# Rotation pairs exchanged by DMA, and a reordered passage from attention to the experts

## What was changed

1. Rotation of every attention unit but the first of a layer: VectorE multiplies the biased bank by the sine into `turn` and by the cosine into the tile, both in place of partition; SyncE copies `turn` to `swapped` by two transfers inside SBUF, odd rows to even ones and back (2 x 128 KB); GpSimd subtracts. ScalarE adds the bias only for the first three units. In FFN0 the weight transfers are interleaved with the exchanges on the same queue.
2. Passage: the ring of gated tiles starts in the memory of the probabilities, and GpSimd makes the first ten high parts without waiting for the last output product. The Gelu table is loaded before the last probabilities are copied; two Gelus run inside the attention loop; the gates are transposed and spread earlier; residual work of GpSimd moves behind the first high parts.
3. The second sequence's router no longer uses Exp among the Gelus: ScalarE computes t = tanh(x/4), and four steps of VectorE make ((1 + t) / (1 - t)) squared, which is e to the x.

```diff
-BY_ACT = {FFN0: (3, 4, 6, 8, 10), FFN1: tuple(range(4, UNITS, 2))}
...
-LAST_PAIR, POST_Z, POST_ROUTER = OUT_AT + 1, UNITS, UNITS + 1
+LAST_PAIR, POST_Z, POST_ROUTER = OUT_AT + 1, UNITS - 1, UNITS
...
-ROUTE_Z, ROUTE_LOGITS, ROUTE_GT = 3, 6, 20
-ROUTE_LOW, ROUTE_GT_OUT = 8, 25
-ROUTE_STEPS = {11 + i: i for i in range(3)}
-ROUTE_STEPS.update({15 + i: 3 + i for i in range(9)})
-ROUTE_EXP_AFTER = 17
+ROUTE_Z, ROUTE_LOGITS, ROUTE_GT = 3, 6, 23
+ROUTE_LOW, ROUTE_GT_OUT = 8, 28
+ROUTE_STEPS = {10 + i: i for i in range(3)}
+ROUTE_POWERS = {14 + i: i for i in range(4)}
+ROUTE_STEPS.update({18 + i: 3 + i for i in range(9)})
+ROUTE_TANH_AFTER = 16
+EARLY = 10
+IN_G, IN_TAIL = 6, 2
+FIRST_RESIDUAL_AFTER = {3 + 2 * i: i for i in range(4)}
+SPREAD_FIRST = 6
...
-        gated_hi = [gated[:, 2 * k, :] for k in range(PAIRS)]
-        gated_lo = [gated[:, 2 * k + 1, :] for k in range(PAIRS)]
+        in_ring = lambda e: (e - IN_G) % PAIRS
+        gated_hi = lambda e: gated[:, 2 * in_ring(e), :]
+        gated_lo = lambda e: gated[:, 2 * in_ring(e) + 1, :]
...
-            return layer != RET and (u < QKS or u in BY_ACT[layer])
+            return layer != RET and u < QKS
...
-        high_by_act = lambda e: e % 4 != 3
-        low_by_pool = lambda e: e > 3 and e % 3 == 1
+        high_by_act = lambda e: e >= EARLY and e % 4 != 3
+        low_by_pool = lambda e: e >= EARLY and e % 3 == 1
...
+            def swap_pairs(layer, u):
+
+                sp.wait_ge(qk_mul.sem, qk_mul.at(layer, u + 1))
+                if u >= 2:
+                    sp.wait_ge(qk_rot.sem, qk_rot.at(layer, u - 1))
+                for odd in range(2):
+                    sp.dma_start(swap_tile[u % 2][odd::2, :], turn_tile[u % 2][1 - odd::2, :]).then_inc(s_swapped[u % 2], 16)
...
+            for c in range(SLOTS):
+                stream(c)
+            for u in range(1, UNITS):
+                swap_pairs(FFN0, u)
+                for c in {UNITS - 2: (12, 13), UNITS - 1: (14, 15)}.get(u, (u + 2,)):
+                    if SLOTS <= c < (12 if u < UNITS - 2 else len(STREAM)):
+                        stream(c)
...
+            for u in range(1, UNITS):
+                swap_pairs(FFN1, u)
...
+                if by_dma(layer, u):
+                    pool.wait_ge(qk_cos.sem, qk_cos.at(layer, u + 1))
+                    pool.wait_ge(*swapped_by_dma(layer, u))
+                    pool.tensor_tensor(dst, dst, swapped, ALU.subtract).then_inc(qk_rot.sem, 1)
+                    return
...
-                pool.wait_ge(o_acc.sem, o_acc.at(layer, CB))
+                pool.wait_ge(pt.sem, pt.at(layer, UNITS))
                 for e in range(ALL_ITEMS):
+                    if e == IN_G:
+                        pool.wait_ge(o_acc.sem, o_acc.at(layer, CB))
                     if not high_by_act(e):
                         high_part(layer, e)
+                    if e in FIRST_RESIDUAL_AFTER:
+                        residual(layer, 0, FIRST_RESIDUAL_AFTER[e])
...
+            def router_tanh(layer):
+                w = slots_of[1]
+                act.wait_ge(lg_sub.sem, lg_sub.at(layer, 2))
+                act.activation(ex[:, w, :], lg[:, w, :], ACT.Tanh, scale=0.25).then_inc(lg_exp.sem, 1)
...
+                    if u == UNITS:
+                        probabilities_out(layer, UNITS - 2)
                     if u == UNITS + 1:
-                        router_exp(layer, 0)
+                        router_exp(layer)
+                        fetch_gelu()
+                        probabilities_out(layer, UNITS - 1)
...
+                    if u == POST_Z:
+                        high_part(layer, 1, 0, col("g2"))
+                        probabilities_out(layer, UNITS - LAG)
...
+                    if u == UNITS + 2:
+                        for e in range(IN_TAIL):
+                            hidden(layer, e)
+                        if layer == FFN0:
+                            high_weights(STREAM[-1])
...
+                    if u == POST_ROUTER + 1:
+                        expert_in(layer, 0)
+                    if u == POST_ROUTER + 2:
+                        if layer == FFN0:
+                            for wait in last_lows(REW1):
+                                pe.wait_ge(*wait)
+                        pe.wait_ge(lg_sub.sem, lg_sub.at(layer, 1))
+                        expert_in(layer, 1)
                 context(layer, UNITS - 1)
-                if layer == FFN0:
-                    for wait in last_lows(SMALL_WEIGHTS + STREAM):
-                        pe.wait_ge(*wait)
-                expert_in(layer, 0)
-                pe.wait_ge(lg_sub.sem, lg_sub.at(layer, 1))
-                expert_in(layer, 1)
+                gates_transposed(layer, 0)
+                expert_in(layer, 2)
                 pe.wait_ge(c_out.sem, c_out.at(layer, UNITS - 1))
                 output(layer, 1, HP - 2, HP - 1)
-                expert_in(layer, 2)
-                gates_transposed(layer, 0)
+                spread(layer, 1)
+                spread(layer, 2)
                 pe.wait_ge(c_out.sem, c_out.at(layer, UNITS))
                 output(layer, 1, HP - 1, HP)
                 expert_in(layer, 3)
-                spread(layer, 1)
-                spread(layer, 2)
                 for e in range(4, AHEAD):
                     expert_in(layer, e)
+                    if e - 1 < SPREAD_FIRST:
+                        spread(layer, e - 1)
+                if layer == FFN0:
+                    for wait in last_lows(STREAM):
+                        pe.wait_ge(*wait)
...
+                turn = turn_tile[u % 2]
+                if by_dma(layer, u) and u >= 3:
+                    dve.wait_ge(*swapped_by_dma(layer, u - 2))
                 if not by_act(layer, u):
 
                     hp = unit(u)[1]
-                    ps, tile, swapped = two(qk_ps(layer, u)), two(tile), two(swapped)
+                    ps = two(qk_ps(layer, u))
                     dve.wait_ge(qk_acc.sem, qk_acc.at(layer, u + 1))
-                    dve.stream_shuffle(swap_tile[u % 2], qk_ps(layer, u), swap).then_inc(qk_swap.sem, 1)
-                    for c, bias in enumerate((qbh[:, hp:hp + 1], col("kb", hp))):
-                        last = dve.scalar_tensor_tensor(out=tile[:, c, :], in0=ps[:, c, :], scalar=bias, in1=cosT[:, :],
-                                                        op0=ALU.add, op1=ALU.mult)
-                    last.then_inc(qk_read_dve.sem, 1)
-                    dve.wait_ge(qk_swap.sem, qk_swap.at(layer, u + 1))
-                    for c, bias in enumerate((qbh[:, HP + hp:HP + hp + 1], col("kbs", hp))):
-                        last = dve.scalar_tensor_tensor(out=swapped[:, c, :], in0=swapped[:, c, :], scalar=bias, in1=sinT[:, :],
-                                                        op0=ALU.add, op1=ALU.mult)
-                    last.then_inc(qk_mul.sem, 1)
+                    for dst, by in ((turn, sinT), (tile, cosT)):
+                        for c, bias in enumerate((qbh[:, hp:hp + 1], col("kb", hp))):
+                            last = dve.scalar_tensor_tensor(out=two(dst)[:, c, :], in0=ps[:, c, :], scalar=bias, in1=by[:, :],
+                                                            op0=ALU.add, op1=ALU.mult)
+                        last.then_inc((qk_mul if by is sinT else qk_cos).sem, 1)
+                elif by_dma(layer, u):
+                    dve.wait_ge(*qk_read(layer, u))
+                    dve.tensor_tensor(two(turn), two(tile), table(sinT), ALU.mult).then_inc(qk_mul.sem, 1)
+                    dve.tensor_tensor(two(tile), two(tile), table(cosT), ALU.mult).then_inc(qk_cos.sem, 1)
...
+            def power_step(layer, i):
+
+                e_, d = ex[:, slots_of[1], :], lg[:, slots_of[1], :]
+                if i == 0:
+                    dve.wait_ge(lg_exp.sem, lg_exp.at(layer, 2))
+                    dve.tensor_scalar(d, e_, -1.0, 1.0, ALU.mult, ALU.add).then_inc(pw_step.sem, 1)
+                else:
+                    dve.wait_ge(pw_step.sem, pw_step.at(layer, i))
+                    if i == 1:
+                        dve.reciprocal(d, d).then_inc(pw_step.sem, 1)
+                    elif i == 2:
+                        dve.scalar_tensor_tensor(out=e_, in0=e_, scalar=1.0, in1=d, op0=ALU.add, op1=ALU.mult)\
+                            .then_inc(pw_step.sem, 1)
+                    else:
+                        dve.tensor_tensor(e_, e_, e_, ALU.mult).then_inc(pw_step.sem, 1)
```

More of the change, by code:

```diff
@@ L245, in build @@
         two = lambda ap: ap.rearrange("p (c s) -> p c s", c=2)
-        qk_tile, swap_tile = e_tile[0:QKS], e_tile[QKS:QKS + 2]
+        qk_tile, swap_tile, turn_tile = e_tile[0:QKS], e_tile[QKS:QKS + 2], e_tile[6:8]
         rqk_tile = e_tile
@@ L364, in build @@
         qk_acc = signal("qk_acc", UNITS, RUNITS)
+        by_dma = lambda layer, u: layer != RET and u > 0
+        s_swapped = [sem(f"s_swapped{j}") for j in range(2)]
```

(90 more changed lines are left out.)

13 lines of the change are left out of this document (6 added, 7 removed).

## The computation

```python
x = x + 0.5 * ffn(layernorm(x))
x = x + ret(layernorm(x))
x = x + 0.5 * ffn(layernorm(x))

def ffn(x):                               # d = 128, 16 heads of 64, 31 routed experts, top 3
    xn = rmsnorm(x, gamma1)
    q, k, v = heads(xn @ q_w + q_b), heads(xn @ k_w + k_b), heads(xn @ v_w + v_b)
    q, k = rope(q), rope(k)               # even and odd features paired: x1 c - x2 s, x1 s + x2 c
    attn = softmax(causal(q @ k.T / 8))
    ao = (attn @ v) @ o_w + o_b + xn
    an = rmsnorm(ao, gamma2)
    shared = gelu(an @ sh_w1 + sh_b1) @ sh_w2 + sh_b2
    aff = softmax(an @ router_w + router_b)
    gates = aff where among the top 3 of 31, else 0
    h = gelu(an @ re_w1[e] + re_b1[e])    # every expert, 128 wide
    routed = sum_e gates[e] * (h[e] @ re_w2[e] + re_b2[e])
    return shared + routed + an + ao

def ret(x):                               # 8 heads: rotary, scores times a decay, group norm, silu gate
    ...
```

## The kernel as it stood

| what | before |
|---|---|
| time, median of 3 (lowest, highest) | 361.13 us (360.56, 361.31) |
| the profiled execution: its own time, its span | 361.4 us, 359.4 us |
| busy: TensorE (PE), VectorE (DVE), ScalarE (ACT), GpSimd (POOL) | 328.2, 282.9, 265.8, 222.7 us |
| chain that ended last: PE, DVE, ACT, POOL, issue | 43, 21, 13, 12, 6% of the span |
| expert weights, 256 KB each: issue to landing | 2.8 us (E), 5.6 us (C) |
| the late constants of 1 MB (decay), 512 KB (ow, rwo): issue to landing | 7.8, 5.3, 9.3 us |

### Its profile

The page is one execution under the profiler, slowest core; times in us unless marked ns, Lnnn a source line. Parts: engine busy times, 40 slices in busy tenths (PEclk is TensorE's granted clock), DMA queues, the critical chain, the costliest instruction groups (busy, mean ns, idle before and its releaser), DMA issues.

```text
span 359.4 us, 7733 instructions; the slowest of 8 cores (357.5 to 359.4 us)
## 1 busy us (share of the span) xinstructions
PE 328.2 (91%) x2656; PEld 283.9 (79%) x2656; DVE 282.9 (79%) x771; ACT 265.8 (74%) x738; POOL 222.7 (62%) x318
## 2 busy tenths in 40 slices
PE   8767989799899999999998988999999999899995
PEld 8546767688788898987887887677878787899994
DVE  3898989958467999997699559699985547697885
ACT  3767988869678998673476576598995877888882
POOL 2346899999616776563257654479999633355442
PEclk9989899999999999999999999699999999999999
DMA  6920661012600000000000000000000000000000
GB/s 145 229 88 20 185 207 31 0 32 83 177 0 0 3 3 0 2 2 1 2 2 0 3 0 0 2 1 2 2 1 3 2 0 2 0 4 3 15 2 15
DMA packets 8918, 11.37 MB, mean 32 GB/s; under 512 B 1456, under 2 KB 6448, under 8 KB 8752
## 3 DMA queue, kind: packets, MB, share of 16 engines
q1 hardware_dynamic: 8880, 10.88, 11.1%
HBM read 10.62 MB, written 0.26 MB: 30 GB/s over the span
## 4 chain that ended last, share of the span: by engine, by line
PE 43%; DVE 21%; ACT 13%; POOL 12%; issue 6%; DMA 2%; SPq 1%; POOLq 0%; DVEq 0%; ACTq 0%
POOL G L590 6%; PE scores L928 6%; PE bank L928 5%; PE transposes L1137 4%; PE transposes L928 4%; PE bank L959 4%; POOL E L549 4%; PE bank L1137 3%; PE scores L989 3%; PE scores L1128 3%; DVE V L1567 3%; PE transposes L1003 3%; DVE gated L1571 2%; PE bank L1016 2%; ACT V L796 2%
## 5 line engine op out<-in xcount | busy, mean ns | idle before, releaser
L590 POOL TENSOR_SCALAR G<-G,rinv 128x128 f32<-128x128 f32 (+1 forms) x128 | 67.6, 545 | 2.8 <-DVE rinv L1466 2.8
L549 POOL TENSOR_TENSOR E<-E 128x512 f32<-128x512 f32 x34 | 44.4, 1306 | 30.6 <-DVE E L1459 20.6
L740 ACT ACTIVATE G<-scores,negm 128x128 f32<-128x128 f32 (+1 forms) x128 | 52.2, 423 | 13.9 <-DVE negm L1472 13.8
L1567 DVE TENSOR_TENSOR V<-V,scores 128x256 f32<-128x256 f32 x124 | 50.3, 414 | 11.0 <-PE scores L1128 8.9
L1571 DVE TENSOR_TENSOR gated<-V,gated 128x256 fp32r<-128x256 f32 x88 | 49.9, 571 | 0.3 <-ACT gated L811 0.3
L796 ACT ACTIVATE V<-scores,c_cols 128x256 f32<-128x256 f32 x86 | 40.2, 474 | 9.4 <-PE scores L928 7.7
L612 POOL TENSOR_SCALAR gated<-V 128x256 fp32r<-128x256 f32 x32 | 15.8, 494 | 50.3 <-DVE V L1567 50.2
L811 ACT ACTIVATE gated<-V 128x256 fp32r<-128x256 f32 x96 | 39.5, 413 | 8.3 <-DVE V L1567 8.1
L1128 PE MATMUL scores<-gates,sel 128*128 128x256 f32 x124 | 35.7, 295 | 3.2 <-DVE V L1567 2.8
L989 PE MATMUL scores<-E 64*128 64x128 f32 x384 | 31.5, 299 | 2.5 <-POOL E L549 2.5
L1137 PE MATMUL transposes<-gated,hi_rew 128*128 128x256 f32 x124 | 33.1, 288 | 0.8 <-POOL gated L617 0.8
(11 more groups left out here) (312 smaller groups left out, 1043.9 us busy)
## 6 DMA issues: line engine op xcount, KB each, us to landing
C<-in_rew SPq DMA_DIRECT2D x8, 256.0 KB, 5.6
E<-in_rew SPq DMA_DIRECT2D x4, 256.0 KB, 2.8
c_decay<-in_decay SPq DMA_DIRECT2D x1, 1024.0 KB, 7.8
G<-in_wv SPq DMA_DIRECT2D x2, 256.0 KB, 6.1
c_ow<-in_ow SPq DMA_DIRECT2D x1, 512.0 KB, 5.3
c_rwo<-in_rwo SPq DMA_DIRECT2D x1, 512.0 KB, 9.3
N<-in_rew SPq DMA_DIRECT2D x2, 256.0 KB, 2.7
E<-in_rwv SPq DMA_DIRECT2D x2, 256.0 KB, 5.4
```

Of the source, the lines that this page charges most:

```text
L549: pool.tensor_tensor(dst, dst, swapped, ALU.add).then_inc(qk_rot.sem, 1)
L590: last = pool.tensor_scalar(w, w, rinv[:, n % NPB, q, h:h + 1], 1.0, ALU.mult, ALU.mult)
L740: last = act.activation(prob[:, u % NPB, h, a:b], S[u % 2][:, h, a:b], ACT.Exp, bias=negm[:, u % 2, q, h:h + 1], accum_out=rsum[:, u % NPB ...
L1567: dve.tensor_tensor(hsb[e % NH], hsb[e % NH], gate_ps(e), ALU.mult).then_inc(hg_out.sem, 1)
```

## Expected

Bounds: TensorE and GpSimd in mid-attention, TensorE and VectorE in the first expert stage, a chain through ScalarE in the passage between. From 361.1 us, 1 for rotation and 10 for the passage came off: 350 us, range 342 to 359.

## Timing with the edit

Change in run time: +2.3%.

The change made the kernel slower: 368.96 us median (368.22 to 369.28) against 360.85 us (360.55 to 361.31), ratio 1.0226, 95% interval 1.021 to 1.0242. The profiled execution has a span of 367.1 us against 359.4 us, core 7 the slowest in both.

What follows compares the result with a forecast made beforehand.

Steps and rivals of the forecast that it cites:

- The exchange by transfer has nearly three units of lead, which should hide it except around the 2 MB of late constants: Rotation in the attention stages: waits for exchanges take 1 us off the 2 us gain counted in the first attention.
- That is 5 us a layer, 10 in all: Passage from attention to experts: Exp detour 2.5 us, other table load about 0.5, gated items and gates 2, per layer.
- VectorE would cap the gain in the first layer: First layer's passage: VectorE, 28 of 30 us busy, caps the gain, taking over two low parts and four power steps.
- the router's Exp among the Gelus: Inside the running experts: two table loads disappear, about 3.3 us, of which 2.5 us stay gained in each layer.
- three table loads a layer on the chain that ended last: Each expert stage: three table loads of 1.28 us lie on the chain through ScalarE.
- The earlier place of the Gelu table's load: Passage: this load moves ahead of the last probabilities, where TensorE also waits, worth about 0.5 us.
- the earlier spreads: Passage: gates spread earlier, counted with the first gated items' missing wait as 2 us a layer together.
- The first gated items no longer wait for the last output product: Passage: that wait goes, counted with the earlier spreading of gates as 2 us a layer together.
- A unit's four reads of the bank: Rotation on VectorE: 4 x 0.47 = 1.9 us, so about 0.9 us a unit leaves VectorE.
- that gives nothing in the middle of the last attention: Last attention: no gain from relieving VectorE, since the add stays on GpSimd and matmuls on TensorE, both full.
- The way to the other side: Attention: GpSimd waits about 0.5 us for each of 30 exchanges, 15 us more, 365 us; slower had chance 0.10.

## Looking back

### Why the prediction was wrong

The forecast was 350 us, faster; the kernel took 368.96 us against 360.85 us. Two steps failed.

**1. "The exchange by transfer has nearly three units of lead, which should hide it except around the 2 MB of late constants", priced at 1 us.** This is the main cause of the loss. The place was named; the size was wrong by a factor of about nine, and the lead wasn't there. In the first attention SyncE issued five constants for later stages and a weight piece, 2.5 MB, ahead of unit 7's exchange (units are counted from 0) in the same queue. The exchange could have gone at 42.3 us, when VectorE's sine product was ready; it was issued at 44.99 us and landed at 53.9 us. GpSimd, which subtracts what was exchanged, stood 8.43 us, TensorE, which needed GpSimd's next division, 9.13 us, and TensorE came back to half the granted clock, so that six transposes took 1.54 us instead of 0.87. The scores of that unit came 9.1 us late, and the lateness stayed. With the constants moved behind the exchanges (512 KB behind the tenth, the rest behind the last) and TensorE's waits for them adapted, the kernel took 361.75 us, 7.2 us less: 0.2% above the kernel before, where the change had cost 2.3%.

The three units, about 10.5 us at 3.5 us each, are the lead of the scores on TensorE. GpSimd, in the order of its program, reaches the subtraction far sooner: in the changed kernel 2.1 us after the exchange is issued (median of 30), while an exchange takes 2.6 us from its issue to its second landing (median). So GpSimd waited for 24 of the 30, 45.2 us in all. Most of these waits cost nothing that shows: with the constants moved it still waited 33.9 us, in a kernel 0.2% above the one before. The long one cost the 7 us. The prediction should have counted what stands ahead of an exchange: the constants and the piece kept SyncE from 39.6 to 44.9 us, and 2.5 MB at the 240 to 264 GB/s of the stretch take about 10 us, to about 50 us (an estimate). Served in order, the exchange comes after that; it landed at 53.9 us. The Trainium skill, page "DMA: Bandwidth & Descriptors", section "Queues, rings and completion order", says that on each transfer engine descriptors are taken in ring order; the trace agrees, with 8.1 us from issue to landing there against a median of 2.1 us.

**2. "That is 5 us a layer, 10 in all", for the reordered passage from attention to the experts.** In sum it gave nothing: the passage alone, with the old rotation, took 361.29 us against 361.44 us. From the last unit's scores to the last gate product (medians of the eight cores) it took 67.5 us against 69.6 in the last layer, but 77.2 against 75.0 in the first. The prediction had said that VectorE would cap the gain in the first layer, and yet took nothing off for it.

One term was there, smaller than assumed: the router's Exp among the Gelus, two table loads of 1.28 us a layer, costs 3.0 us in the whole kernel (364.71 us with it, 361.75 us without it), not 5, and that is net of the four small VectorE steps that replace it. The forecast counted three table loads a layer on the chain that ended last; in the kernel before that holds for the first layer, while in the last one only 0.65 us of the two Exp loads lies on it. Yet Exp is worth 0.7 us in the first layer and 1.8 us in the last (from the last unit's scores to the last gate product, on cores with a full clock), so the share of the chain didn't tell the worth. The earlier place of the Gelu table's load, 0.5 us a layer in the forecast, wasn't measured by itself.

Another term had the wrong sign: the earlier spreads (a spread lays out an item's gate in one of two banks for VectorE). With three more of them ahead of the first output product, TensorE had to wait for VectorE's products, 1.14 and 0.85 us, and the first output product came 18.2 us after the last unit's scores in the last layer (16.5 us before the change); with the old order of the spreads it came after 15.3 us, and the passage alone took 359.42 us, 1.9 us less. The granted clock has a share in it: with the early spreads it fell to half in the passage in 8 of 16 cases (eight cores, two layers), where the first to the tenth gate product then took 10.4 to 10.6 us and not 9.1; with the old order it never fell.

A third term, "The first gated items no longer wait for the last output product", didn't come true for VectorE, as its timeline in the passage alone shows:

```profile
295.36 0.42 DVE L1654 CAST gates<-scores 128x256 fp32r<-128x256 f32 x1 [1.62 <-PE scores L1084]
296.92 0.42 DVE L1577 TENSOR_TENSOR N<-bank,N 128x256 f32<-128x256 f32 x1 [1.13 <-PE bank L1014]
298.10 0.17 DVE L1582 TENSOR_SCALAR wv<-wv 128x2 f32<-128x2 f32 x1 [0.76 <-ACT N L792]
298.18 0.42 DVE L1668 TENSOR_TENSOR V<-V,scores 128x256 f32<-128x256 f32 x1
```

The gates are ready at 295.8 us, but in VectorE's program the sum with the last output product (L1577) and the mean of its squares (L1582) stand ahead of the first gate product (L1668). GpSimd was freed of the wait for the first six items, VectorE was not. The first gate product came 13.8 us after the last unit's scores, 14.4 us before the change. What this order costs in time wasn't tried by itself. The measured parts (3.0 us for the missing Exp, 0.9 us for giving GpSimd the first ten high parts, less 1.9 us for the spreads) would leave about 2 us of gain where none was measured. They are lost in the first layer: even with the old order of the spreads its stretch takes 75.4 us against 75.0 before, while the last layer's takes 67.0 against 69.6. Which of its instructions cost this is open.

**What held.** A unit's four reads of the bank take 4 x 0.48 = 1.9 us, as said, and VectorE is relieved (282.9 to 269.6 us busy in all). As said too, that gives nothing in the middle of the last attention: TensorE was and is full there, and the units follow each other after 3.5 us in both kernels. The gain of 2.6 us in the last attention came from its first units, not foreseen. It is spent elsewhere: the changed kernel with the constants moved, 361.75 us, is no faster than the same passage with the old rotation, 361.29 us. By the medians of the eight cores, the exchange makes the first attention 1.0 us longer and brings the first gate product 0.9 us later in the first layer and 0.6 us in the last. The last unit's exchange takes 1.8 us of that: with this one back on VectorE in both layers, the kernel took 359.99 us. The way to the other side that the prediction gave, 15 us spread over 30 exchanges of 0.5 us, named the engine that would wait, GpSimd, but one wait of 8.43 us made the loss.

### What to carry to other kernels

A transfer on the critical loop must not share a queue with bulk loads unless these are placed where the loop doesn't need it: count the bytes and the issues ahead of it, not only its own landing time, and count its lead up to the first engine that waits for it in order (here GpSimd, 2.1 us), not up to the last (TensorE, three units). When an order is moved earlier on one engine, read the program of every engine that takes part: a wait that is gone on one (GpSimd) may still stand on another (VectorE), and a step that is early on an in-order engine blocks what stood behind it (TensorE's spreads through two banks). A change made of parts is measured part by part and layer by layer: here a gain of 2.1 us in the last layer and a loss of 2.2 us in the first hid in a sum of zero.

### What the runs showed of the hardware that was not expected

GpSimd's division became shorter although the change didn't touch it: 450 ns against 545 ns, 12.4 us less in all. It follows the form of the rotation: with VectorE's own exchange put back and the passage kept, it is 545 ns again, by the groups of that run's page:

```profile
L627 POOL TENSOR_SCALAR G<-G,rinv 128x128 f32<-128x128 f32 (+1 forms) x128 | 67.6, 545 | 5.2 <-DVE rinv L1548 5.2
```

In the old rotation VectorE's sine product reads two operands from SBUF (563 to 591 ns); in the new one, for all units but the first three of a layer, every product takes one of them from PSUM (476 to 479 ns). The Trainium skill, page "SBUF — State Buffer", section "SBUF: two separate sides", says that a VectorE operation with two SBUF inputs and a GpSimd operation that reads SBUF take turns on a shared port; these numbers agree with it, but no run changed the operands alone.

The issue of one transfer kept SyncE for 0.33 to 1.75 us (0.4 to 0.6 us mostly), so the five constants and the piece took it 5.3 us before any byte of unit 7's exchange could start. After 9.1 us without a matmul TensorE worked at half the granted clock (0.50 from 58.5 to 63 us). In the passage alone, waits of 1.14 and 0.85 us were followed by half the clock too, in 8 of 16 cases.
